# Weight maxima moved into the projections, scaling passes moved to ScalarE, variance in parts, query loads in two halves

### Which function is being tuned?

```python
def fake_quant(x, scale, qmin, qmax):
    q = jnp.clip(jnp.round(x / scale), qmin, qmax) * scale
    return x + jax.lax.stop_gradient(q - x)
def weight_scale(W):
    return jax.lax.stop_gradient(jnp.max(jnp.abs(W))) / SIGNED_MAX      # 7
# attention: q = rope(LN(x) @ Wq), k, v from ctx @ Wkv
logits = jnp.einsum('bqhd,bkhd->bhqk', q, k) * scale
attn = jnp.einsum('bhqk,bkhd->bqhd', softmax(logits), v)
x = x + attn.reshape(b, n, 256) @ Wout + bout
# FFN on LN(x)
x_q = fake_quant(x, s1, -8, 7)
sw1 = weight_scale(W1); W1_q = fake_quant(W1, sw1, -8, 7)
h = jnp.einsum('bsd,fd->bsf', x_q, W1_q) + fake_quant(b1, s1 * sw1, INT32_MIN, INT32_MAX)
h_q = fake_quant(relu(h), s2, 0, 15)
sw2 = weight_scale(W2); W2_q = fake_quant(W2, sw2, -8, 7)
out = jnp.einsum('bsf,df->bsd', h_q, W2_q) + fake_quant(b2, s2 * sw2, INT32_MIN, INT32_MAX)
```

### What was edited?

Four half-size raw copies of the two weight matrices are loaded early into a part of the queries' and keys' buffer that attention does not need yet; VectorE takes their maxima of absolute value between the projections, and both weight scales are known before the loop. The zero copy that had filled that part by DMA is replaced by two ScalarE passes. The weights are loaded again for use, in other steps than before; ScalarE scales them and adds the rounding constant in steps 6 to 13, and VectorE rounds and clips in one pass. Bias arithmetic moves to steps 1 to 4, the variance of the first half to steps 11 and 12. ScalarE normalises the first two blocks of FFN queries; the constant row comes earlier. Each load of the queries' two copies for the logits is split, one copy ahead of the next `max_row` and one behind it. Pads on GpSimd are written earlier. The diff, cut to its core:

```diff
-    w1f, w2f = trig_or_ffn[:, 0:4 * WIDE], hl_or_h[:, :].bitcast(f32)
+    w1f, w2f = trig_or_ffn[:, 0:4 * WIDE], trig_or_ffn[:, 4 * WIDE:8 * WIDE]
...
+    rnd = sb("rnd", [P, 1])
+    raw = qk[:, 1, 1, :, :].rearrange("p h t -> p (h t)").bitcast(f32).rearrange("p (i h n) -> p i h n", i=2, h=2)
...
+            for i in range(2):
+                for half in range(2):
+                    source = t[("w1", "w2")[i]].rearrange("(h k p) n -> h p k n", p=P, h=2)[half]
+                    sp.dma_start(raw[:, i, half, :].rearrange("p (k n) -> p k n", k=(1, FT // 2)[i]), source).then_inc(ld_raw[i][half], 16)
             sp.dma_start(bout[:, :], t["bout"].rearrange("(a n) -> a n", a=1).to_broadcast([P, DIM])).then_inc(ld_bout, 16)
...
-            sp.dma_start(qk[0:KROWS, 1, 1, :, :].rearrange("r h t -> r (h t)"),
-                         qk[0:KROWS, 0, 1, :, :].rearrange("r h t -> r (h t)")).then_inc(ld_zero, 16)
...
-            def load_main_q(chunk, b):
+            def load_main_q(chunk, b, copy):
                 for row, heads, cols in shares():
-                    for r in (row, row + 2 * HD):
-                        sp.dma_start(qk[r:r + 2 * HD, b, 0, heads, :].rearrange("r h t -> r (h t)"),
-                                     chunk_of(0, chunk)[:, cols]).then_inc(ld_main[b], 16)
+                    r = row + 2 * HD * copy
+                    sp.dma_start(qk[r:r + 2 * HD, b, 0, heads, :].rearrange("r h t -> r (h t)"),
+                                 chunk_of(0, chunk)[:, cols]).then_inc(ld_main[b], 16)
...
 
             def extras(p):
 
-                if p == 1:
-                    store_keys(2, 0)
-                    store_keys(2, 1)
-                if p == 2:
+                if p in (1, 2):
+                    store_keys(2, p - 1)
+                if p == 3:
                     store_queries(2)
-                if 2 <= p < 6:
-                    load_weights(0, p - 2)
-                if p in (5, 6):
-                    store_keys(3, p - 5)
-                if p == 7:
+                if p in (6, 7):
+                    store_keys(3, p - 6)
+                if p == 8:
                     store_queries(3)
-                if 8 <= p < 12:
-                    load_weights(1, p - 8)
+                for i, steps in enumerate(((3, 4, 5, 5), (7, 8, 9, 10))):
+                    for q in range(4):
+                        if steps[q] == p:
+                            load_weights(i, q)
...
                     max_row(it, 0)
+                    load_main_q(chunk, 0, 1)
                     load_v(p, 0)
                     if it < TAIL - 1:
-                        sp.wait_ge(scr_ok[it + 1], STORES)
+                        sp.wait_ge(keys_ok[it + 1], KEY_STORES)
                         sp.wait_ge(s_ps, GROUPS * (p + 2))
                         load_max_k(chunk + 2, 0)
                     extras(p)
                     max_row(it, 1)
                     if it < TAIL - 1:
+                        sp.wait_ge(queries_ok[it + 1], QUERY_STORES)
                         load_max_q(chunk + 2, 0)
                     load_main_k(chunk + 1, 1)
-                    load_main_q(chunk + 1, 1)
+                    load_main_q(chunk + 1, 1, 0)
                     extras(p + 1)
                 max_row(it, 2)
+                if it:
+                    load_main_q(chunk + 1, 1, 1)
...
-                    load_main_q(chunk + 2, 0)
+                    load_main_q(chunk + 2, 0, 0)
...
+            pads(0)
+            pads(1)
+            pool.memset(xln_or_v[:, WT * DIM:], 0.0).then_inc(v_clear, 1)
             pool.wait_ge(consts_ok, 2)
             rstd1(0, 0, WT)
-            pool.wait_ge(consts_ok, 4)
-            pool.wait_ge(rows_ok, 1)
-            pool.memset(xln_or_v[:, WT * DIM:], 0.0).then_inc(v_clear, 1)
-            pads(0)
             for i in range(2):
                 pool.memset(v_all[:, :, i, :, HD], 1.0 - i).then_inc(v_ones, 1)
-            pool.wait_ge(v_ones, 2)
             rstd1(1, WT, TILES)
-            pads(1)
             for n in range(NWIDE):
                 rotate(n, 1)
...
-            for j in range(3):
+            for j in range(4):
                 low_part(*lagged(TAIL - 1, j, 2))
                 add_bias(*lagged(TAIL - 1, j, 2))
-            low_part(TAIL - 1, 1)
-            rstd2(0)
-            add_bias(TAIL - 1, 1)
+                if j == 1:
+                    rstd2(0)
...
+            def clear_maxima(b, i):
+
+                part = qk[:, b, 1, i * HEADS // 2:(i + 1) * HEADS // 2, :].rearrange("p h t -> p (h t)").bitcast(f32)
                 nc.scalar.activation(part, zero[:, 0:1].to_broadcast([P, HEADS * CHUNK // 4]), ACT.Copy
                                      ).then_inc(zeros_ok, 1)
+
+            for i in range(2):
+                clear_maxima(0, i)
             act.wait_ge(trig_arg, 1)
             nc.scalar.activation(trig[:, :], y8[:, :], ACT.Sin).then_inc(trig_ok, 1)
...
+                if n < 2:
+                    act.wait_ge(wm_ok[n], 1)
+                    clear_maxima(1, n)
...
+            def weight_scaled(i, q):
+
+                act.wait_ge(ld_w[i][q], 16)
+                if i == 0 and q == 0:
+                    act.wait_ge(isw_ok, 1)
+                    act.wait_ge(rows_ok, 2)
+                part = (w1f, w2f)[i][:, q * WIDE:(q + 1) * WIDE]
+                nc.scalar.activation(part, part, ACT.Identity, scale=ISW[:, i:i + 1], bias=rnd[:, 0:1]).then_inc(ws_ok[i], 1)
+
+            def first_normalised(tile):
+
+                if tile == 0:
+                    act.wait_ge(rs_ok, 1)
+                if tile == WT:
+                    act.wait_ge(xqb_ok, 1)
+                nc.scalar.activation(xq[:, tile % WT, :], x_sb[:, tile, :], ACT.Identity, scale=rs[:, tile:tile + 1],
+                                     bias=nmr[:, tile:tile + 1]).then_inc(xqa_ok, 1)
...
+                s = 4 * it + j
+                if 6 <= s < 14:
+                    weight_scaled((s - 6) // 4, (s - 6) % 4)
+                if s in (14, 15):
+                    for tile in range(2):
...
             step(TAIL, 0)
+            for tile in range(WT, 2 * WT):
+                first_normalised(tile)
             last_exponents()
...
-            def weight_max(i, q):
-
-                dve.wait_ge((ld_wf, ld_w2)[i], 16 * (q + 1))
-                part = (w1f, w2f)[i][:, q * WIDE:(q + 1) * WIDE]
-                ins = V.tensor_reduce(wmax[:, i, q:q + 1], part, AX.X, ALU.max, apply_absolute_value=True)
-                if q == 3:
+            def weight_max(i, half):
+
+                dve.wait_ge(ld_raw[i][half], 16)
+                ins = V.tensor_reduce(wmax[:, i, half:half + 1], raw[:, i, half, :], AX.X, ALU.max,
+                                      apply_absolute_value=True)
+                if half:
                     link(ins)
                     V.tensor_reduce(wmaxp[:, i:i + 1], wmax[:, i, :], AX.X, ALU.max).then_inc(wm_ok[i], 1)
 
...
+            def weight_row_max():
+
+                dve.wait_ge(wm_ps, 2)
+                for i in range(2):
+                    ins = V.tensor_reduce(wmaxa[:, i:i + 1], ps[:, i, 0:P], AX.X, ALU.max)
+                ins.then_inc(wma_ok, 1)
+
+            def scales():
+
+                dve.wait_ge(wma_ok, 1)
+                dve.wait_ge(ld_misc, LD_MISC)
+                V.reciprocal(IS12, s12[:, :])
+                link(V.tensor_scalar(SW, wmaxa[:, :], 1.0 / SMAX, None, ALU.mult))
+                V.reciprocal(ISW, SW).then_inc(isw_ok, 1)
+                link(V.tensor_tensor(C12, s12[:, :], SW, ALU.mult))
+
+            def biases(part):
 
                 if part == 0:
-                    dve.wait_ge(ld_misc, LD_MISC)
-                    V.reciprocal(IS12, s12[:, :])
-                    scales(0)
+                    V.tensor_tensor(UA[:, 0:1], C12[:, 0:1], IS12[:, 1:2], ALU.mult)
+                    link(V.reciprocal(IC12, C12))
+                    V.tensor_scalar(b1i[:, :], b1[:, :], IC12[:, 0:1], -I32, ALU.mult, ALU.max)
+                    link(V.tensor_scalar(b2i, b2[:, :], IC12[:, 1:2], -I32, ALU.mult, ALU.max))
                 elif part == 1:
-                    link(V.tensor_scalar(b1i[:, :], b1[:, :], IC12[:, 0:1], -I32, ALU.mult, ALU.max))
-                elif part == 2:
-                    link(V.tensor_scalar(b1i[:, :], b1i[:, :], I32, ROUND, ALU.min, ALU.add))
-                elif part == 3:
-                    link(V.tensor_scalar(b1i[:, :], b1i[:, :], ROUND, UA[:, 0:1], ALU.subtract, ALU.mult))
+                    V.tensor_scalar(b1i[:, :], b1i[:, :], I32, ROUND, ALU.min, ALU.add)
+                    link(V.tensor_scalar(b2i, b2i, I32, ROUND, ALU.min, ALU.add))
                 else:
+                    V.tensor_scalar(b1i[:, :], b1i[:, :], ROUND, UA[:, 0:1], ALU.subtract, ALU.mult)
+                    link(V.tensor_scalar(b2i, b2i, ROUND, None, ALU.subtract))
                     V.tensor_scalar(b1u[:, :], b1i[:, :], QOFF, None, ALU.add).then_inc(bu_ok, 1)
...
```

(158 more changed lines are left out.)

53 lines of the change are left out of this document (13 added, 40 removed).

### Where does the old version spend its time?

How to read it: one execution, slowest core, us unless ns; L and a number is a source line. 1 busy time by engine, 2 the same in 40 slices (tenths; PEclk the granted TensorE clock), 3 DMA queues, 4 the chain that set the end, 5 groups by cost and what they waited for, 6 DMA issues and landing times.

```text
span 233.9 us, 5540 instructions
## 1 busy us (share of the span) xinstructions
PE 177.0 (76%) x2082; PEld 118.9 (51%) x2082; DVE 171.3 (73%) x351; ACT 146.5 (63%) x247; POOL 147.7 (63%) x138
## 2 busy tenths in 40 slices
PE   0496999983376999959987977756864868759984
PEld 0262366542175766637665655544544445536663
DVE  2667589889544588854879799997499783779542
ACT  6767565941375788846778467772664564747850
POOL 0399799997356788875588487872596304764100
PEclk9996799999555599995999799996785897979999
DMA  6999994899998887899967679371000000011213
GB/s 135 312 340 222 227 256 146 161 192 273 193 137 234 211 181 199 190 241 213 239 166 181 136 194 188 80 144 34 1 4 0 1 3 0 0 45 48 90 45 135
DMA packets 32541, 33.88 MB, mean 145 GB/s; under 512 B 6412, under 2 KB 29092, under 8 KB 32292
## 3 DMA queue, kind: packets, MB, share of 16 engines
q1 hardware_dynamic: 32192, 33.33, 61.1%
q10 hardware_dynamic: 324, 0.22, 0.4%
HBM read 18.99 MB, written 8.39 MB: 117 GB/s over the span
## 4 chain that ended last, share of the span: by engine, by line
PE 31%; DVE 22%; POOL 19%; issue 13%; ACT 6%; DMA 4%; SPq 2%; ACTq 0%; POOLq 0%; DVEq 0%
PE ps L1213 6%; POOL prod_or_out L499 6%; POOL proj_or_probs L499 5%; POOL rot_or_w L459 5%; PE ps L1302 5%; PE ps L1190 4%; PE ps L1290 4%; DVE trig_or_ffn L975 4%; DVE nmax L873 3%; PE ps L1167 3%; PE ps L1094 3%; DVE prod_or_out L843 3%; DMA proj_w_or_b<-in_wk 2%; DMA qk<-mrow 2%; PE ps L1114 2%
## 5 line engine op out<-in xcount | busy, mean ns | idle before, releaser
L628 ACT ACTIVATE ctx_or_p<-ps 128x512 f32<-128x512 f32 x64 | 37.5, 585 | 34.9 <-PE ps L1167 34.9
L873 DVE TENSOR_REDUCE nmax<-ps 128x8 f32<-128x512 f32 x64 | 42.3, 687 | 16.1 <-PE ps L1114 15.3
L499 POOL TENSOR_TENSOR prod_or_out<-ctx_or_p,prod_or_out 128x512 f16<-128x512 f32 x32 | 37.1, 1173 | 21.8 <-ACT prod_or_out L640 21.8
L499 POOL TENSOR_TENSOR proj_or_probs<-ctx_or_p,proj_or_probs 128x512 f16<-128x512 f32 x32 | 36.6, 1158 | 17.3 <-ACT proj_or_probs L640 17.2
L1114 PE MATMUL ps<-qk,q_st 96*64 96x192 f16 (+2 forms) x416 | 30.3, 266 | 15.4 <-DVE nmax L873 15.2
L1167 PE MATMUL ps<-qk,k_st 97*64 97x192 f16 (+2 forms) x416 | 30.2, 267 | 7.5 <-issue 4.7
L1114 PEld LDWEIGHTS ps<-qk,q_st 96*64 96x64 f16 x416 | 18.8, 127 | 24.0 <-DVE nmax L873 15.0
L459 POOL TENSOR_TENSOR rot_or_w<-prod_or_out 128x512 f32<-128x512 f32 x16 | 23.0, 1454 | 3.3 <-DVE prod_or_out L843 2.8
L1167 PEld LDWEIGHTS ps<-qk,k_st 97*64 97x64 f16 x416 | 17.4, 124 | 13.7 <-issue 11.8
L1213 PE MATMUL ps<-wo,o_buf 128*128 128x256 f32 x64 | 22.6, 486 | 1.1 <-ACT o_buf L648 1.1
L843 DVE TENSOR_TENSOR prod_or_out<-ps,trig_or_ffn 128x512 f32<-128x512 f32 x32 | 20.0, 682 | 4.3 <-PE ps L1094 2.7
(11 more groups left out here) (124 smaller groups left out, 341.7 us busy)
## 6 DMA issues: line engine op xcount, KB each, us to landing
k_scr<-hl_or_h SPq DMA_DIRECT2D x12, 256.0 KB, 4.1
k_st<-k_scr SPq DMA_DIRECT2D x16, 176.0 KB, 3.6
qk<-q_scr SPq DMA_DIRECT2D x32, 88.0 KB, 4.1
xln_or_v<-v_all SPq DMA_DIRECT2D x16, 144.0 KB, 3.1
out_y<-prod_or_out SPq DMA_DIRECT2D x8, 256.0 KB, 2.1
x_sb<-in_x SPq DMA_DIRECT2D x1, 1536.0 KB, 9.6
qk<-qk SPq DMA_DIRECT2D x1, 1536.0 KB, 14.8
q_scr<-proj_or_probs SPq DMA_DIRECT2D x6, 256.0 KB, 3.8
```

The source lines that it names most:

```text
L499: nc.gpsimd.tensor_tensor(p_lo[ph % 2][:, cols], p32[:, g, :], p_hi[ph % 2][:, cols], ALU.subtract).then_inc(plo_ok, 1)
L628: nc.scalar.activation(p32[:, g, :], ps[:, 2 + g % 2, :], ACT.Exp, scale=SM_SCALE).then_inc(exp_ok, 1)
L873: V.tensor_reduce(nmax[:, ph % 2, HG * g:HG * g + HG], ps[:, g % 2, :].rearrange("p (h k) -> p h k", k=SEQ), AX.X, ALU.max, negate=True).t ...
```

### How fast was the old version?

| what | value |
|---|---|
| time, median of 3 runs | 236.73 us (235.67 to 237.23) |
| the profiled execution's own time | 235.72 us |
| span of the profiled execution | 233.9 us |
| mean granted TensorE clock | 0.861 of full speed |
| busy: TensorE, VectorE, ScalarE, GpSimd | 177.0, 171.3, 146.5, 147.7 us |
| VectorE busy, 0-20, 20-40, 40-60 us | 11.46, 15.32, 18.40 us |
| DMA share, same stretches | 0.95, 0.89, 0.98 |
| VectorE busy, 75-90, 90-105 us (15 us each) | 11.04, 11.78 us |
| VectorE busy, 120-135, 135-150 us | 12.48, 14.41 us |
| GpSimd busy, 90-105, 135-150 us | 12.65, 11.61 us |
| ScalarE busy, 90-105, 135-150 us | 11.34, 11.33 us |

### What was expected?

No single engine was taken to bound attention: each step lasts as long as the busiest of GpSimd, VectorE and ScalarE. Terms 8 + 7 + 1 - 2.5 - 2 - 1.5 = 10 us took 236.7 to 226.7 us; predicted 226.5 us, range 218 to 234.

### What happened to the run time?

Run time went up by 3.1%.

The changed kernel takes 244.07 us (median of 4 runs, 243.22 to 244.85) where the kernel before takes 236.82 us in the same series: ratio 1.031, 95% interval 1.025 to 1.037. It is slower by 3.1%. Executions of one kernel scatter by up to 4%, and a ratio with an interval leaves out those more than 1.5% above the fastest of their kernel. The profiled execution took 244.84 us, span 242.9 us, mean granted clock 0.838 (before 0.861).

What follows compares the result with a forecast made beforehand.

Steps and rivals of the forecast that it cites:

- 8 us gained in the attention loop: Attention steps led by VectorE return to near 6 us: about 1 us in each of four, 4.5 us at the variance.
- 7 us in the FFN tail: Behind the loop, ScalarE normalises ahead and the constant row comes earlier, against TensorE waits of 7.3 and 2.9 us.
- 1 us by the query loads: Halved loads and the dropped zero copy together give 1 us.
- 2.5 us for bias arithmetic: Bias ops of up to 1 us each enter the first attention steps and make VectorE lead, costing 2.5 us.
- 2 us for ScalarE's new passes: Eight passes of about 0.6 us and eight normalisations, against perhaps 1 us of slack a step, cost 2 us.
- 1.5 us at the start: Cost of late raw loads and of what VectorE's 2.7 us query-projection wait does not cover of four maxima (5.4 us).
- 4.5 us of gain for taking the variance out of its step: In the attention loop, the variance moves into two earlier steps with little else, gaining 4.5 us, its pieces costing part again.
- The rival named in the forecast: Raw copies late in a full DMA stage, VectorE idle before projections, ScalarE leading every loop step: 240 us; chance of slower 0.06.

### Why was the prediction wrong?

I forecast 226.5 us, that is 10 us faster; measured were 244.07 us, 7.3 us slower (ratio 1.031). The sum had 8 us gained in the attention loop, 7 us in the FFN tail and 1 us by the query loads, against 2.5 us for bias arithmetic, 2 us for ScalarE's new passes and 1.5 us at the start. The main cause of the loss is the order of two small pieces of work on GpSimd. The change also moved them, and the sum had no term for either: with one line put right for each, and nothing else, the kernel took 231.03 us against 237.47 us for the kernel before.

**First slip: memsets beside casts (5 to 6 us).** The step that failed: the sum put the earlier pads on GpSimd at nothing, without a reason. Putting the pads first also dropped a wait, so that two memsets of 2.3 us each came directly behind GpSimd's first power at 11.13 us, beside VectorE's casts of the trigonometric table. A cast of 128 x 128 elements that took 0.23 us before took 4.68 us and ended with the memsets; the first attention exponential moved from 65.4 to 73.4 us. With one wait put back ahead of the memsets the cast took 0.23 us again, the first exponential came at 67.4 us, and the kernel went from ratio 1.031 to 1.009 (1.004 to 1.014). The cast gives 4.4 of these 6.1 us; the rest came behind it, while TensorE worked at a granted clock of 0.50 where it was 1.00 with the wait. On VectorE and GpSimd the Trainium skill's page "SBUF — State Buffer", in its section "Who interferes with whom", says that the two share one pair of ports, that a copy or cast can enter a two-port mode and then contends for it, and that whoever issues first has the pair for the whole instruction while the other is fully blocked. The trace agrees in that the cast stood until GpSimd was done; but it stood for both memsets, 4.58 us and not the 2.34 us of one, and its recorded start is 0.01 us ahead of the first. The trace of before held the sign already: a VectorE op on 128 x 12 elements took 1.27 us beside the same memsets, where it takes 0.17 us in the changed kernel with no memset beside it.

**Second slip: a power one step late (4 to 7 us).** The step that failed: I counted 4.5 us of gain for taking the variance out of its step and did not ask when the next engine would deliver what follows from it. The variance was ready on VectorE at 156.6 us, but GpSimd had its power placed behind four more subtractions, at 165.05 us, and VectorE stood for it from the end of step 13 on: 4.27 us of waiting, then 1.11 and 1.07 us for two ops of 128 x 8 elements. TensorE waited 5.36 us for the next reduction, where the kernel before had waited 4.31 us behind the variance, and ScalarE 5.10 us for TensorE. With the power one step earlier in GpSimd's order, and nothing else changed, the ratio was 1.005 by the medians of all executions (1.012 without those more than 1.5% above the fastest), that wait was gone, and the loop went from 106.2 to 102.1 us; on top of the wait ahead of the memsets it went from 107.6 to 100.2 us.

**The two together account for the loss.** Of the 3.1%, the memsets put right alone took back 2.2%, the power put right alone 1.9 to 2.6%. With both put right, and the rest of the change left as it was, the ratio was 0.973 by medians (231.03 us against 237.47 us), so the loss is theirs and what remains is a gain. The two together take back more (5.8%) than each alone adds up to, and no run shows why. With the queries' loads also put together as before it was 0.968 (0.962 to 0.973), 229.2 us, which lies in the range that I gave (218 to 234 us).

**A third term was mis-sized: the query loads.** I gave the halved query loads and a dropped copy a gain of 1 us. In the changed kernel TensorE stood 16.1 us ahead of the logits' matmuls where it had stood 7.5 us, mostly for these loads, and with the two slips mended it still did. That takes back nearly all that the moved work gained in the loop: TensorE's wait for VectorE's maxima fell from 15.4 us to 5.5 us, but the loop took 100.2 us for 99.2 us. Halving is not shown to be the cause: with the copies together again, and nothing else changed, the ratio was 1.028 (1.019 to 1.036), the 1.031 of the changed kernel lies within that, and TensorE waited in the same two steps. With the two slips mended, putting the scratch stores back in their old steps brought the named waits for the query loads from 12.4 to 7.4 us, but the time is not shown to fall (225.96 to 234.68 us without, 226.80 to 230.12 us with it). A full DMA stage could be behind it (the share of the DMA engines was 0.94 from 85 to 110 us and 0.87 from 110 to 135 us), but with both slips mended and the copies together, at 229.17 us, the shares there were 1.03 and 0.91. The cause of these waits stays open.

**What was right.** The tail behind the last reduction went from 69.2 to 63.3 us, 5.9 us for the 7 us of the sum, and to 59.7 us with the slips mended. Loop steps with weight work went from 6.9 to 5.8 us where nothing else disturbed them, and ScalarE's passes, for which I took 2 us, left such steps at 5.8 us. The bias arithmetic in the first steps, for which I took 2.5 us, cost nothing visible: from the row copy of step 1 to that of step 5 it is 28.3 us (70.34 to 98.67 us) and was 29.2 us (61.92 to 91.16 us). The start was 1.9 us longer than before once the memsets were out of the way, near the 1.5 us that I took for the maxima and the raw copies, but that is partly luck: 0.9 us of it is there when VectorE's first products start (22.17 us for 21.28 us), and by the rows it comes from the earlier pads. Beside one of their memsets (5.53 us, 1.27 us long) a VectorE op on 128 x 128 elements at 5.61 us took 1.27 us, where the same op took 0.23 us before. No run put those pads back.

**The rival named in the forecast** (raw copies late, VectorE still ahead of the projections, ScalarE leading every step, 240 us) was near in time and wrong in mechanism: the first maximum started at 20.86 us, directly behind VectorE's own variance at 20.77 us, so the raw copy was there, and undisturbed steps were no longer than before.

### What carries over to other kernels?

When a diff moves the setup of one engine, look for what it now runs beside, not only for what it waits for: an idle engine is free only if its work does not block the engine that leads. When a result is computed in pieces on one engine and finished on another, follow each handover in the other engine's program order, lags of the pipeline included; a power of 1.65 us placed one step late held three engines for 5 us. And when a large change comes out slower, cut the span at a few landmarks first: here start and loop lost 15 us and the tail gained 6, which pointed to the two lines to undo.

### Unexpected on the hardware

- One cast of 0.23 us lasted 4.68 us beside two back-to-back memsets of GpSimd, though the trace has it start 0.01 us ahead of the first; the cast waited for two instructions, not for one. Twelve row statistics of VectorE beside the same memsets in the kernel before took 4.02 us, as without them (4.00 us after).
- GpSimd's power costs by the column: 1.03 us for 128 x 4, 1.65 us for 128 x 8 and 2.27 us for 128 x 12 elements.
